# Five bands of 64 places in a graph layer kernel: the sparse rows regrouped, the band offsets made last in an iteration, the root of a tile taken behind the next tile's first sign

## The chip, the cores and the metric

The kernel runs on one core of a Trainium2 chip. The metric is the time of one execution on the device in microseconds (us), the median over runs. Engines are TensorE (PE, its weight loads PEld), VectorE (DVE), ScalarE (ACT), GpSimd (POOL) and SyncE (SP); each works through its own queue in order and waits on semaphores.

## The reference

Two graph layers over 10000 nodes of width 128, with one adjacency matrix `adj` of 10000 x 10000 floats (400 MB), in which about 2 of 10000 entries and the diagonal are not zero:

```
h  = item_feat @ W_item.T + b_item
x1 = layernorm(x + relu(adj @ h + x @ W_user.T + b_user))
d  = sum(adj, axis=1) ** -0.5
A  = d[:, None] * adj * d[None, :]
out = layernorm(x1 + relu(A @ x1 @ W1))
```

## The kernel before, in words

The kernel reads the dense matrix once and finds the non-zero entries on the way. There are 79 row tiles of 128 rows (NT); a tile comes in four pieces of 128 x 2500 floats, into a ring of seven buffers. All work is one loop over iterations `i`, in which each engine does its part for several tiles at once, written out by hand in each engine's program (`for i in range(ITERS)`): what an engine does first in an iteration, it does first on the chip.

For tile `t` the stages are these.

- Iteration t: ScalarE takes the sign of each piece (L946); TensorE folds the signs with powers of two (`fold`, L710), so that bit masks of 500 columns stand in PSUM.
- Iteration t+1: VectorE finds up to 16 columns for each row (`find`, from L1139) and counts how many of them lie at or above each band's threshold (`cs_all`, L1168); it also reads the tile's diagonal (`own_diagonal`, L1114), which frees a piece. At the end of its iteration TensorE makes the places of the rows' entries within the bands (`offsets`, L719 to L723).
- Iteration t+2: VectorE makes step masks (`row_steps`, L1126 to L1132), TensorE turns them into one entry per partition (`entry_fields`, L729), VectorE reads off column, row and value index (`entries`, L1176 to L1195). GpSimd then gathers the values from `adj` and the rows from `item` (`gather_items`, L636 to L646), by indirect DMAs of 128 rows each.
- Iteration t+3: VectorE masks the values and builds scatter matrices (`scatter`, L1202, L1207).
- Iterations t+4 to t+7: TensorE multiplies them into a sum (`aggregate`, L738), VectorE adds the diagonal (L1217), TensorE projects, VectorE makes residual and variance (`residual`, L1222 to L1226), ScalarE takes the roots of variance and degree (`sq`, L1015), VectorE normalizes (`norm`, L1231, L1232), TensorE multiplies by W1, ScalarE scales (L960) and stores y (L955).

The columns are cut into five bands by the limits `ENDS`, in tiles. Before, four bands have 64 places per tile, and two tiles share one chunk of 128 places; the last band (`WIDE`, the columns of the first 28 tiles) has 128 places for each tile. A tile so has three chunks to gather (CH = 3), of which two are half its own. For the second layer the y rows are gathered by chunks (`gather_y`, L612): 79 of the wide band and 40 for each of the four others, 239 in all. A chunk can be gathered as soon as the y of its band are stored; the planner at the top of the function (`early`, `early_sums`) hands out up to five such early chunks per iteration while the adjacency still streams. For these VectorE builds matrices (`scatter2`, L1258), TensorE multiplies (`sum_chunks`, L797), VectorE adds the products into `zacc` (`add_sums`, L1266, L1270). 183 chunks are early, in 209 sums. The 56 others come behind the loop, band 0 (the columns of the last tiles) last; then VectorE and ScalarE do the second layer norm by groups of eight tiles, and SyncE stores.

What orders the part around the change: in TensorE's iteration i stand four folds of tile i, between them the later stages of older tiles, and at the end `sum_chunks(i - 1)` and `offsets(i - 1)`. In VectorE's stand `own_diagonal(i - 1)`, `row_steps(i - 2)`, `norm(i - 6)`, `add_sums(i - 2)`, the early matrices, `find(i - 1)`, `entries(i - 2)`, `scatter(i - 3)`, `add_diagonal(i - 4)`, `residual(i - 5)`. In ScalarE's stand the four signs with copies between them, and behind the fourth the root of tile i - 5.

## Time and profile before

| what | number |
|---|---|
| median of three runs | 1315.95 us (1312.88 to 1316.54) |
| profiled execution, its own time | 1312.53 us |
| its span from the first to the last instruction | 1310.9 us |
| VectorE busy | 1035.4 us (79%) |
| TensorE busy | 904.3 us (69%) |
| ScalarE busy | 891.5 us (68%) |
| GpSimd busy | 742.8 us (57%) |
| DMA | 443.03 MB, mean 338 GB/s |

The span has two parts. While the matrix streams, the DMA engines move around 400 GB/s; this lasts for some 33 of the 40 slices of the page. Then follows a tail in which they move 20 to 110 GB/s and the late chunks are gathered, multiplied and normalized. A share of busy time over the whole span mixes both.

### The profile page before, as it was taken

Reading aid. Unit: us, or ns where it says so; the run is one execution under the profiler, and the core shown is the slowest. Engines: PE = TensorE matmul, PEld = TensorE weight load, DVE = VectorE, ACT = ScalarE, POOL = GpSimd, SP = SyncE. Lnnn points to the kernel's source line nnn. Section 1 sums busy time; section 2 is a strip of 40 time slices with the busy share of each in tenths; the row PEclk is TensorE's granted clock in tenths of the full one; section 3 lists DMA queues with packets and bytes.
Section 4 is the critical chain, followed back from the end, with each engine's and each line's share of the span. In section 5 each row is a group of like instructions: output and inputs, shape, how many; then the busy total and the mean of one; then the engine's idle time right before and its main releaser. Section 6 shows DMA issues by size and latency. Waiting matters only on the chain. (4 is left out here: it accounts for less than half of the span.)

```text
span 1310.9 us, 20968 instructions
## 1 busy us (share of the span) xinstructions
PE 904.3 (69%) x4587; PEld 528.9 (40%) x4587; DVE 1035.4 (79%) x5383; ACT 891.5 (68%) x1288; POOL 742.8 (57%) x912
## 2 busy tenths in 40 slices
PE   3667766677766666767667767767876787858653
PEld 1234444333333333444434434434444444435442
DVE  3587787887877777888888888988899798764796
ACT  5777787877877777667887678777777777411144
POOL 1335435445354445775566757576675677566774
PEclk9688788877778898787988889887889888565555
DMA  9999999999999999999999999999999997101143
GB/s 381 405 409 408 366 400 405 391 403 409 408 386 402 395 392 391 357 367 398 403 403 388 401 379 388 397 402 405 376 397 395 394 369 225 27 20 34 41 112 88
DMA packets 111476, 443.03 MB, mean 338 GB/s; under 512 B 23664, under 2 KB 64164, under 8 KB 71348
## 3 DMA queue, kind: packets, MB, share of 16 engines
q1 hardware_dynamic: 66004, 410.46, 78.5%
q0 software_dynamic: 22816, 20.92, 5.6%
q10 hardware_dynamic: 22528, 10.25, 2.8%
q8 instruction: 43, 0.70, 0.2%
q14 instruction: 85, 0.70, 0.1%
HBM read 441.75 MB, written 10.24 MB: 345 GB/s over the span
## 5 line engine op out<-in xcount | busy, mean ns | idle before, releaser
L946 ACT ACTIVATE signs<-arena 128x2500 bf16<-128x2500 f32 (+1 forms) x316 | 721.2, 2283 | 67.9 <-DMA arena<-in_adj_dram 55.8
L710 PE MATMUL bank<-signs,pow 128*128 128x500 bf16 (+1 forms) x1580 | 490.1, 451 | 318.5 <-ACT signs L946 316.3
L710 PEld LDWEIGHTS bank<-signs,pow 128*128 128x128 bf16 (+1 forms) x1580 | 155.4, 111 | 530.7 <-ACT signs L946 373.2
L646 POOL DMA_INDIRECT G<-in_L_gnn_item_feat_dram,jall x237 | 237.5, 1002 | 72.2 <-issue 71.9
L642 POOL DMA_INDIRECT vraw<-in_adj_dram,vix x237 | 228.0, 962 | 68.7 <-issue 64.5
L636 POOL TENSOR_TENSOR vix<-rel,tile_base 128x3 uint32<-128x3 uint32 x79 | 15.3, 194 | 290.7 <-DVE vall L1202 252.8
L612 POOL DMA_INDIRECT Gy<-y_scratch,jpair x145 | 146.2, 1008 | 47.3 <-issue 41.4
L1015 ACT ACTIVATE sq<-agg 128x2 f32<-128x2 f32 x79 | 16.0, 202 | 193.0 <-DVE agg L1226 192.7
L612 POOL DMA_INDIRECT Gy<-y_scratch,jall x78 | 78.1, 1002 | 61.1 <-PE bank L797 31.8
L797 PE MATMUL bank<-Gy,My 64*128 64x128 f32 (+1 forms) x576 | 82.8, 333 | 17.4 <-DMA Gy<-y_scratch,jpair 11.5
L738 PEld LDWEIGHTS bank<-G,M 128*128 128x128 f32 x474 | 83.4, 238 | 17.5 <-issue 7.9
L797 PEld LDWEIGHTS bank<-Gy,My 64*128 64x128 f32 (+1 forms) x576 | 64.0, 218 | 43.1 <-issue 31.1
L1217 DVE SCALAR_TENSOR_TENSOR agg<-own,diag,bank 128x129 f32<-128x129 f32 x79 | 27.5, 348 | 68.0 <-PE bank L738 67.9
L738 PE MATMUL bank<-G,M 128*128 128x129 f32 x474 | 80.8, 316 | 0.0
L1207 DVE TENSOR_SCALAR M<-iota_e,rall,vall 128x128 f32<-128x128 f32 x237 | 69.5, 354 | 3.7 <-DVE vall L1202 0.6
L1126 DVE CAST fields<-bank 128x21 bf16<-128x21 f32 x79 | 13.9, 176 | 66.0 <-PE bank L723 64.4
L1139 DVE TENSOR_REDUCE low_all<-bank 128x1 f32<-128x500 f32 x79 | 52.8, 669 | 13.3 <-PE bank L710 13.3
L946 ACT ACTIVATION_READ_ACCUMULATOR signs<-arena 128x1 f32 (+1 forms) x316 | 59.0, 187 | 0.0
L966 ACT ACTIVATE arena<-arena,sq 128x128 f32<-128x128 f32 x79 | 31.7, 402 | 38.5 <-ACT arena L960 38.5
L1024 ACT ACTIVATE arena<-arena 128x128 f32<-128x128 f32 x79 | 32.5, 482 | 34.8 <-DVE arena L1393 34.8
L765 PE MATMUL bank<-WuT,xT 128*128 128x128 f32 x158 | 50.2, 410 | 0.0
L764 PE MATMUL bank<-bias,rs 2*128 2x128 f32 x158 | 46.9, 384 | 0.0
(179 smaller groups left out, 1824.1 us busy)
## 6 DMA issues: line engine op xcount, KB each, us to landing
arena<-in_adj_dram SPq DMA_DIRECT2D x312, 1250.0 KB, 16.3
own<-in_L_gnn_item_feat_dram ACTq DMA_DIRECT2D x78, 64.0 KB
y_scratch<-arena ACTq DMA_DIRECT2D x78, 64.0 KB, 8.1
arena<-in_x_dram SPq DMA_DIRECT2D x9, 512.0 KB, 16.2
out_dram<-arena SPq DMA_DIRECT2D x18, 256.0 KB, 2.4
vraw<-in_adj_dram,vix POOLq DMA_INDIRECT x237
G<-in_L_gnn_item_feat_dram,jall POOLq DMA_INDIRECT x237
Gy<-y_scratch,jpair POOLq DMA_INDIRECT x145, 4.7
```

What stands on the lines that cost most here:

```text
L612: pool.indirect_dma_start(into, None, y_dram[0:known, :], bass.IndirectOffsetOnAxis(ap=index, axis=0), bounds_check=known - 1, oob_is_err= ...
L642: pool.indirect_dma_start(vraw[r][:, q:q + 1], None, adj_flat, bass.IndirectOffsetOnAxis(ap=vix[r][:, q:q + 1], axis=0)).then_inc(s_vg[r], 16)
L646: pool.indirect_dma_start(G[r][:, q, 0:D], None, item, bass.IndirectOffsetOnAxis(ap=jall[:, t * CH + q:t * CH + q + 1], axis=0), bounds_ch ...
L710: last = nc.tensor.matmul(psM[t % 2][:, 0:CW], pow2[0:n, blk, :], src[0:n, j * CW:(j + 1) * CW], start=(blk == 0), stop=(blk == NB - 1))
L738: last = nc.tensor.matmul(psG, M[t % 2][:, q, :], G[r][:, q, :], start=(q == 0), stop=(q == CH - 1))
L764: nc.tensor.matmul(psZ, rs2[:, :], bias2[:, 0:D], start=True, stop=False)
L765: nc.tensor.matmul(psZ, xT[t % 2][:, :], WuT[:, :], start=False, stop=False)
L797: return nc.tensor.matmul(into, tables[h, :], gathered[h, :], start=first, stop=last)
L946: nc.scalar.activation(signs[k % SIGN_RING][0:n, :], piece[k % ADJ_RING][0:n, :], ACT.Sign, accum_out=sgn_all[0:n, t, p:p + 1]).then_inc(s ...
L1024: nc.scalar.activation(zacc[:, t, :], xall[:, t, :], ACT.Identity, bias=nmr2[:, t:t + 1], scale=rstd2[:, t:t + 1]).then_inc(s_o, 1)
L1139: nc.vector.tensor_reduce(low_all[:, t:t + 1], m, AX_X, ALU.min)
L1207: last = nc.vector.tensor_scalar(M[t % 2][:, q, :], iota_e[:, :], rall[:, c:c + 1], vall[:, c:c + 1], ALU.is_equal, ALU.mult)
```

## The change

All five bands now have 64 places, and each has 40 chunks that two tiles share: 200 in all. The band of the first columns (`FIRST`) is gathered once per two tiles already in the first layer: when the second tile of a pair is listed (`closes(t)`), VectorE copies the first one's half into its lists, GpSimd gathers the shared values and rows (`vraw_p`, `Gp`) ahead of the tile's own two chunks, and VectorE builds one shared matrix `Mp` (`scatter_shared`), whose halves `aggregate` uses for the one and the other tile. A row at the limit of a full band may be moved to the next band: TensorE counts the ranks in the bands (`ranks`), VectorE shifts the limits (`move_rows`, behind `entries`), and only then TensorE makes the offsets, with the bands' totals beside them. ScalarE's root of tile i - 6 stands behind the first sign of iteration i; VectorE's `norm(i - 6)` stands behind the sums and matrices of the early chunks. By the planner 154 chunks are early, in 274 sums, and 46 late.

```diff
-    ENDS = (28, 40, 53, 65, NT)
+    ENDS = (18, 32, 49, 63, NT)
...
+    def closes(t):
+
+        return t % 2 == 1 or t == NT - 1
...
 # GpSimd, gather_items(t)
+                n, k = (3 if closes(t) else 2), t // 2
...
+                if n == 3:
+
+                    pool.wait_ge(s_valp, max(k - 1, 0))
+                    pool.indirect_dma_start(vraw_p[k % 2][:, :], None, adj_flat,
+                                            bass.IndirectOffsetOnAxis(ap=vix[r][:, 2:3], axis=0)
+                                            ).then_inc(s_vgp[k % 2], 16)
+                    pool.wait_ge(s_agg, max(2 * k - 2, 0))
+                    pool.indirect_dma_start(Gp[k % 2][:, 0:D], None, item,
...
-                for q in range(CH):
+                for q in range(2):
                     pool.indirect_dma_start(vraw[r][:, q:q + 1], None, adj_flat,
...
 # TensorE
+            def ranks(t):
+
+                pe.wait_ge(s_codes, t + 1)
+                pe.wait_ge(s_idx, t)
+                nc.tensor.matmul(psUpto, upto[:, :], cs_all[:, t, 2:NS], start=True, stop=False)
+                nc.tensor.matmul(psUpto, nupto[:, :], cs_all[:, t, 1:NBD], start=False, stop=True).then_inc(s_rank, 1)
+
             def offsets(t):
 
-                pe.wait_ge(s_codes, t + 1)
+
+                pe.wait_ge(s_move, t + 1)
                 pe.wait_ge(s_idx, t)
...
+                nc.tensor.matmul(psTot, ones_m[:, :], ends, start=True, stop=False)
+                nc.tensor.matmul(psTot, nones_m[:, :], starts, start=False, stop=True)
...
 # TensorE, aggregate(t)
-                for q in range(CH):
-                    last = nc.tensor.matmul(psG, M[t % 2][:, q, :], G[r][:, q, :],
-                                            start=(q == 0), stop=(q == CH - 1))
-                last.then_inc(s_agg, 1)
+                for q in range(2):
+                    nc.tensor.matmul(psG, M[t % 2][:, q, :], G[r][:, q, :], start=(q == 0), stop=False)
+                pe.wait_ge(s_Mp, k + 1)
+                pe.wait_ge(s_Gp[k % 2], 16 * (k // 2 + 1))
+                nc.tensor.matmul(psG, Mp[k % 2][h, :], Gp[k % 2][h, :], start=False, stop=True).then_inc(s_agg, 1)
...
                 if i >= 1:
                     sum_chunks(i - 1)
                 if live(i - 1):
+                    ranks(i - 1)
                     offsets(i - 1)
...
 # ScalarE
                 if live(i):
                     sign(i, 0)
+                if live(i - 6):
+                    t = i - 6
+                    act.wait_ge(s_var, t + 1)
+                    act.wait_ge(s_x1, max(t - 1, 0))
+                    nc.scalar.activation(sq[t % 2][:, :], agg[t % 2][:, D:D + 3:2], ACT.Sqrt).then_inc(s_std, 1)
...
                 if live(i):
                     sign(i, 3)
-                if live(i - 5):
-                    t = i - 5
-                    act.wait_ge(s_var, t + 1)
-                    act.wait_ge(s_x1, max(t - 1, 0))
-                    nc.scalar.activation(sq[t % 2][:, :], agg[t % 2][:, D:D + 3:2], ACT.Sqrt).then_inc(s_std, 1)
...
 # VectorE
+            def move_rows(t):
+
+
+                dve.wait_ge(s_rank, t + 1)
+                link(nc.vector.tensor_tensor(in_band[:, :], cs_all[:, t, 2:NS], cs_all[:, t, 1:NBD], ALU.subtract))
+                link(nc.vector.scalar_tensor_tensor(out=moved[:, :], in0=psUpto, scalar=float(HALFP), in1=in_band[:, :],
+                                                    op0=ALU.is_gt, op1=ALU.mult))
+                nc.vector.tensor_tensor(cs_all[:, t, 1:NBD], cs_all[:, t, 1:NBD], moved[:, :], ALU.add).then_inc(s_move, 1)
...
 # VectorE, entries(t)
+                    nc.vector.tensor_tensor(valid[r][h, 0:n], entry_no[h, 0:n], psTot[h, b:NBD:2], ALU.is_lt)
+                    link(nc.vector.tensor_tensor(slot[h, 0:n], entry_no[h, 0:n],
+                                                 psF[h, 1 + b:2 + b + (n - 1) * (NF + 2):NF + 2], ALU.subtract))
...
-                link(nc.vector.tensor_tensor(valid[r][:, :], code[:, :], band_floor[t % 2][:, :], ALU.is_gt))
...
+                    h, of = half(FIRST, t - 1), (t - 1) * CH + 2
+                    nc.vector.tensor_copy(jall[h, t * CH + 2:t * CH + 3], jall[h, of:of + 1])
+                    nc.vector.tensor_copy(rall[h, t * CH + 2:t * CH + 3], rall[h, of:of + 1])
+                    nc.vector.tensor_copy(valid[r][h, 2:3], valid[(t - 1) % RING][h, 2:3])
+                    nc.vector.tensor_copy(rel[r][h, 2:3], rel[(t - 1) % RING][h, 2:3]).then_inc(s_idx, 1)
...
+            def scatter_shared(t):
+
+                r, k, c = t % RING, t // 2, t * CH + 2
+                dve.wait_ge(s_vgp[k % 2], 16 * (k // 2 + 1))
+                dve.wait_ge(s_idx, t + 1)
+                nc.vector.tensor_tensor(vall[:, c:c + 1], vraw_p[k % 2][:, :], valid[r][:, 2:3], ALU.mult).then_inc(s_valp, 1)
+                dve.wait_ge(s_valp, k + 1)
+                dve.wait_ge(s_agg, max(2 * k - 2, 0))
+                nc.vector.tensor_scalar(Mp[k % 2][:, :], iota_e[:, :], rall[:, c:c + 1], vall[:, c:c + 1],
+                                        ALU.is_equal, ALU.mult).then_inc(s_Mp, 1)
...
                     row_steps(i - 2)
-                if live(i - 6):
-                    norm(i - 6)
                 if i >= 2 and early[i - 2]:
                     add_sums(i - 2)
                 for c in early[i - 1] if i >= 1 else []:
                     dve.wait_ge(s_L2, max(c - (MRING - 1), 0))
                     scatter2(c, M2[c % MRING][:, :], s_M2)
+                if live(i - 6):
+                    norm(i - 6)
+                if live(i - 3) and closes(i - 3):
+                    scatter_shared(i - 3)
                 if live(i - 1):
                     find(i - 1)
                 if live(i - 2):
                     entries(i - 2)
+                if live(i - 1):
+                    move_rows(i - 1)
```

How the instructions now stand is shown at three places; in the rows `bank` is PSUM, and the names in brackets are the semaphores that an instruction waits for.

VectorE from the end of `entries` (`rel`) to the variance (the last `agg`), in a tile of the middle of the stream, before:

```order
L1195 SCALAR_TENSOR_TENSOR rel<-bank,col 128x3 [waits vector_steps]
L1202 TENSOR_TENSOR vall<-vraw,valid 128x3 [waits indices_ready,values_gathered0]
L1207 TENSOR_SCALAR M<-iota_e,rall,vall 128x128 [waits aggregate_ready,values_masked]
L1207 TENSOR_SCALAR M<-iota_e,rall,vall 128x128 x2
L1217 SCALAR_TENSOR_TENSOR agg<-own,diag,bank 128x129 [waits aggregate_transposed,std_ready,own_rows_landed2,aggregate_ready]
L1222 SCALAR_TENSOR_TENSOR res<-bank,arena 128x128 [waits z_ready]
L1224 BN_STATS stats<-res 128x6 [waits vector_steps]
L1225 BN_AGGR agg<-stats 128x2 [waits vector_steps]
L1226 TENSOR_SCALAR agg<-agg 128x1 [waits vector_steps]
```

The same stretch now:

```order
L1239 SCALAR_TENSOR_TENSOR rel<-bank,col 128x3 [waits vector_steps]
L1157 TENSOR_TENSOR in_band<-cs_all 128x4 [waits ranks_in_bands_ready]
L1158 SCALAR_TENSOR_TENSOR moved<-bank,in_band 128x4 [waits vector_steps]
L1160 TENSOR_TENSOR cs_all<-cs_all,moved 128x4 [waits vector_steps]
L1260 TENSOR_TENSOR vall<-vraw,valid 128x2 [waits indices_ready,values_gathered0]
L1265 TENSOR_SCALAR M<-iota_e,rall,vall 128x128 [waits aggregate_ready,values_masked]
L1265 TENSOR_SCALAR M<-iota_e,rall,vall 128x128
L1286 SCALAR_TENSOR_TENSOR agg<-own,diag,bank 128x129 [waits aggregate_transposed,std_ready,own_rows_landed2,aggregate_ready]
L1291 SCALAR_TENSOR_TENSOR res<-bank,arena 128x128 [waits z_ready]
L1293 BN_STATS stats<-res 128x6 [waits vector_steps]
L1294 BN_AGGR agg<-stats 128x2 [waits vector_steps]
L1295 TENSOR_SCALAR agg<-agg 128x1 [waits vector_steps]
```

Three instructions and a wait for the ranks came in, and one of three matrices went.

VectorE at the front of an iteration, from the step masks to `find` (`low_all`), before, in an iteration with four early chunks and no sums:

```order
L1129 TENSOR_TENSOR steps_m<-iota_e,bank 128x2x64 x2
L1132 TENSOR_TENSOR steps_m<-iota_e,bank 128x128
L1231 RECIPROCAL scales<-sq 128x2 [waits std_ready]
L1232 TENSOR_SCALAR arena<-res,agg,scales 128x128 [waits vector_steps]
L1258 TENSOR_SCALAR My<-iota_e,rpair,vpair 128x128 [waits pair_lists_merged,chunks_multiplied] x4
L1139 TENSOR_REDUCE low_all<-bank 128x1 [waits signs_folded3]
```

And now, in one with eight sums (`arena<-arena,bank`), four early chunks and a pair that closes:

```order
L1169 TENSOR_TENSOR steps_m<-iota_e,bank 128x3x64
L1169 TENSOR_TENSOR steps_m<-iota_e,bank 128x2x64
L1340 TENSOR_TENSOR arena<-arena,bank 128x128 [waits chunks_summed,chunks_multiplied]
L1340 TENSOR_TENSOR arena<-arena,bank 128x128 [waits chunks_summed] x7
L1328 TENSOR_SCALAR My<-iota_e,rpair,vpair 128x128 [waits pair_lists_merged,chunks_multiplied] x4
L1300 RECIPROCAL scales<-sq 128x2 [waits std_ready]
L1301 TENSOR_SCALAR arena<-res,agg,scales 128x128 [waits vector_steps]
L1274 TENSOR_TENSOR vall<-vraw_p,valid 128x1 [waits indices_ready,shared_values_gathered0]
L1277 TENSOR_SCALAR Mp<-iota_e,rall,vall 128x128 [waits aggregate_ready,shared_values_masked]
L1178 TENSOR_REDUCE low_all<-bank 128x1 [waits signs_folded3]
```

The normalization moved behind sums and matrices, and the shared value with its matrix came in ahead of `find`.

ScalarE around the root `sq`, before:

```order
L1008 COPY x1T<-bank 128x128 [waits x1_multiplied]
L946 ACTIVATE signs,sgn_all<-arena 128x2500 [waits signs_folded0,adj_landed6]
L1015 ACTIVATE sq<-agg 128x2 [waits x1_ready,variance_ready]
L946 ACTIVATE signs,sgn_all<-arena 128x2500 [waits signs_folded1,adj_landed0]
L960 ACTIVATE arena<-bank,scales 128x128 [waits x1_ready,x1_multiplied]
```

And now:

```order
L1043 COPY x1T<-bank 128x128 [waits x1_multiplied]
L976 ACTIVATE signs,sgn_all<-arena 128x2500 [waits signs_folded0,adj_landed6]
L976 ACTIVATE signs,sgn_all<-arena 128x2500 [waits signs_folded1,adj_landed0]
L1016 ACTIVATE sq<-agg 128x2 [waits x1_ready,variance_ready]
L990 ACTIVATE arena<-bank,scales 128x128 [waits x1_ready,x1_multiplied]
```

The root moved behind one more sign, the first of the next tile.

## Rows read from the trace of the kernel before

**Rows 1.** The page's first line.

```profile
span 1310.9 us, 20968 instructions
```

**Rows 2.** Table by stages: busy us (instructions) by engine, granted clock, DMA share, GB/s.

```profile
core 0: us, PE busy (x) PEld busy (x) DVE busy (x) ACT busy (x) POOL busy (x), PEclk, DMA share, GB/s
400.00:500.00 100.00, 68.62 (x350) 39.36 (x348) 77.98 (x422) 77.86 (x109) 47.81 (x61) 0.87 0.99 393
800.00:900.00 100.00, 71.00 (x411) 42.11 (x409) 86.30 (x453) 77.19 (x107) 66.23 (x79) 0.90 1.02 400
```

**Rows 3.** Waits: engine, line, waited for: us in total, times, longest us.

```profile
ACT sq L1015 <- DVE agg L1226: 192.7, 71, 9.7
```

**Rows 4.** Timeline, VectorE, first instruction of `find`: tiles 4, 34 and 77; start, us.

```profile
77.25 0.67 DVE L1139 TENSOR_REDUCE low_all<-bank 128x1 f32<-128x500 f32 x1
...
491.77 0.67 DVE L1139 TENSOR_REDUCE low_all<-bank 128x1 f32<-128x500 f32 x1
...
1123.51 0.66 DVE L1139 TENSOR_REDUCE low_all<-bank 128x1 f32<-128x500 f32 x1
```

**Rows 5.** Timeline, ScalarE: the roots of two tiles in turn, light stage.

```profile
408.13 0.20 ACT L1015 ACTIVATE sq<-agg 128x2 f32<-128x2 f32 x1 [2.90 <-DVE agg L1226]
...
420.10 0.20 ACT L1015 ACTIVATE sq<-agg 128x2 f32<-128x2 f32 x1 [0.65 <-DVE agg L1226]
```

**Rows 6.** Timeline, tail: first and last y gather (86 of them), store of last y.

```profile
1174.61 1.00 POOL L612 DMA_INDIRECT Gy<-y_scratch,jall  x1 [0.30 <-issue]
...
1208.54 0.34 ACTq L955 DMA_DIRECT2D y_scratch<-arena  x1
...
1294.11 0.99 POOL L612 DMA_INDIRECT Gy<-y_scratch,jpair  x1 [0.30 <-issue]
```

**Rows 7.** Timeline, all engines, one tile with eight products, from 1106 on.

```profile
1106.51 0.35 ACT L960 ACTIVATE arena<-bank,scales 128x128 f32<-128x128 f32 x1
...
1113.04 2.29 ACT L946 ACTIVATE signs<-arena 128x2500 bf16<-128x2500 f32 x1
...
1115.48 1.23 PE L710 MATMUL bank<-signs,pow 128*128 128x500 bf16 x5 [0.51 <-ACT signs L946]
...
1116.64 1.16 PE L797 MATMUL bank<-Gy,My 64*128 64x128 f32 x16
...
1117.35 0.86 DVE L1207 TENSOR_SCALAR M<-iota_e,rall,vall 128x128 f32<-128x128 f32 x3
...
1118.12 0.34 DVE L1217 SCALAR_TENSOR_TENSOR agg<-own,diag,bank 128x129 f32<-128x129 f32 x1
...
1119.43 0.20 ACT L1015 ACTIVATE sq<-agg 128x2 f32<-128x2 f32 x1 [4.01 <-DVE agg L1226]
...
1120.90 1.66 DVE L1270 TENSOR_TENSOR arena<-arena,bank 128x128 f32<-128x128 f32 x8
...
1122.48 1.10 DVE L1258 TENSOR_SCALAR My<-iota_e,rpair,vpair 128x128 f32<-128x128 f32 x4
```

**Rows 8.** Timeline, TensorE: a fold and eight products, both at 1.2 GHz.

```profile
1121.96 2.26 PE L710 MATMUL bank<-signs,pow 16*128 16x500 bf16 x5 [3.73 <-ACT signs L946]
...
1136.64 2.08 PE L797 MATMUL bank<-Gy,My 64*128 64x128 f32 x16
```

**Rows 9.** Timeline: `find` to first value gather; a third value gather and its reader.

```profile
842.35 0.67 DVE L1139 TENSOR_REDUCE low_all<-bank 128x1 f32<-128x500 f32 x1
...
849.86 0.15 DVE L1195 SCALAR_TENSOR_TENSOR rel<-bank,col 128x3 uint32<-128x3 f32 x1
...
850.93 0.98 POOL L642 DMA_INDIRECT vraw<-in_adj_dram,vix  x1 [0.32 <-issue]
...
1093.37 0.94 POOL L642 DMA_INDIRECT vraw<-in_adj_dram,vix  x1 [0.31 <-issue]
...
1101.85 0.16 DVE L1202 TENSOR_TENSOR vall<-vraw,valid 128x3 f32<-128x3 f32 x1 [0.86 <-DMA vraw<-in_adj_dram,vix]
```

**Rows 10.** DMA issues, median us to landing: from 800 to 900, from 1150 to 1230.

```profile
Gy<-y_scratch,jpair POOLq DMA_INDIRECT x15, 6.8
...
Gy<-y_scratch,jpair POOLq DMA_INDIRECT x29, 2.7
```

More of the change, by code:

```diff
@@ L118, in in_turn, with known_at @@
-    def in_turn(t, chunks):
-        return sorted((c for c in chunks if t in tiles_of(order[c])), key=lambda c: place(order[c][0], t))
-    units = [(WIDE, t) for t in range(NT)] + [(b, k) for b in range(WIDE) for k in range(NP)]
+        return [t for t in (2 * unit[1], 2 * unit[1] + 1) if t < NT]
+    def known_at(unit):
+        b, last = unit[0], tiles_of(unit)[-1]
+        return last if b == FIRST else merges[merge_of[last]][1] - 1
+    units = [(b, k) for b in range(NBD) for k in range(NP)]
@@ L122, in gnn_kernel @@
     early, early_sums, order = [], [], []
     for i in range(ITERS - 2):
[L124 to L132 removed]
+        options = []
@@ new lines, in gnn_kernel @@
+        for e in range(2):
+            ready = [u for u in units if u not in order and u[0] > 0 and u[0] % 2 == e
+                     and LAST_TILE[u[0]] <= i - 8 and known_at(u) <= i - 8]
+            mates = collections.Counter(u[1] for u in ready)
+            ready.sort(key=lambda u: (-mates[u[1]], u[1], -u[0]))
+            now = []
+            for u in ready:
+                tiles_now = sorted({t for v in now + [u] for t in tiles_of(v)})
+                if len(now) < EARLY and len(tiles_now) <= 2 * LSLOTS:
+                    now.append(u)
+            options.append(sorted(now, key=lambda u: (u[1], u[0])))
@@ L133, in gnn_kernel @@
+        now = max(options, key=len)
         tiles_now = sorted({t for u in now for t in tiles_of(u)})
-        now = number(tiles_now, now)
         early.append([len(order) + n for n in range(len(now))])
         order += now
-        early_sums.append([(t, in_turn(t, early[i])) for t in tiles_now])
+        early_sums.append([(t, [c for c in early[i] if t in tiles_of(order[c])]) for t in tiles_now])
     early += [[], []]
@@ L244, in gnn_kernel @@
         iota_e = sb("iota_e", [P, P])
-        entry_no = sb("entry_no", [P, CH])
-        band_floor = [sb(f"band_floor{b}", [P, CH]) for b in range(2)]
+        entry_no = sb("entry_no", [P, CH + 1])
+        nones_m = sb("nones_m", [P, P], BF16)
+        upto = sb("upto", [P, P], BF16)
+        nupto = sb("nupto", [P, P], BF16)
+        in_band = sb("in_band", [P, NBD - 1])
+        moved = sb("moved", [P, NBD - 1])
         thr_tab = sb("thr_tab", [P, NBD])
-        cap_tab = sb("cap_tab", [P, NBD])
         halves = sb("halves", [P, SLOTS])
@@ L342, in gnn_kernel @@
         s_vix = sem("value_indices_ready")
+        s_rank = sem("ranks_in_bands_ready")
+        s_move = sem("rows_moved")
+        s_vgp = [sem(f"shared_values_gathered{b}") for b in range(2)]
+        s_valp = sem("shared_values_masked")
+        s_Gp = [sem(f"shared_rows_gathered{b}") for b in range(2)]
+        s_Mp = sem("shared_scatter_ready")
         s_vg = [sem(f"values_gathered{b}") for b in range(RING)]
@@ L597, in gather_y @@
                 known = min((LAST_TILE[b] + 1) * P, N)
-                if b == WIDE:
-                    index = jall[:, n * CH + CH - 1:n * CH + CH]
+                if b == FIRST:
+                    last = tiles_of(order[c])[-1]
+                    index = jall[:, last * CH + 2:last * CH + 3]
                 else:
```

144 lines of the change are left out of this document (69 added, 75 removed).

## The prediction

> **What bounds the kernel now.** I read the page first: one span of 1310.9 us [rows 1], in which the adjacency streams by and a tail follows. Then the table by stages: between 400 and 500 us the DMA engines are busy all the time (share 0.99, 393 GB/s) while VectorE is busy 78 of 100 us; between 800 and 900 the DMA share is 1.02 and VectorE is at 86 [rows 2]. The reader is to see two limits close to each other: the stream itself, and a loop of ScalarE, TensorE and VectorE that must pass one tile on before ScalarE may take the next. The waits say which loop: ScalarE stood 192.7 us before the root `sq` for VectorE's variance [rows 3].
>
> The starts of `low_all`, one per tile, give the pace. From tile 4 to tile 34, before any gather of y, 30 tiles take 414.5 us, 13.82 each; from tile 4 to tile 77 it is 73 tiles in 1046.3 us [rows 4]. By the planner's rules 30 of these 73 iterations carry three or more early chunks, so the 43 light ones at 13.82 leave 15.07 for a heavy one.
>
> In the light stage the loop is shorter than the pace. With TensorE at full clock one root follows another in 11.97 us where ScalarE does not wait for data [rows 5]. So light tiles are held by the DMA stream, with the loop close below; heavy ones by VectorE and GpSimd.
>
> The tail belongs to GpSimd. After the last tile's own gathers it issues 86 gathers of y, from 1174.61 to 1294.11 [rows 6], about 1.3 us each with a few stops, and the program ends 17 us after the last one.
>
> **The change, part by part.** *Loop of ScalarE.* The root moves from behind the fourth sign to behind the next tile's first sign, which takes one sign (about 2.4 us) out of the loop. But `move_rows` puts a new wait into VectorE's order between `entries` and `scatter`: it wants `ranks`, which TensorE does only behind the fourth fold and behind the early products. Behind it on VectorE stand scatter, diagonal, residual and the variance, and for the variance the root and the three signs after it wait. The new loop from root to root, at full clock [rows 7]: 0.11 from the root to the y scaling; 6.53 from there to the start of the fourth sign (1106.51 to 1113.04); 2.44 to the fold; 1.16 for the fold; about 0.25 for two small matmuls and their signal (an estimate from 16 matmuls in 1.16); 0.6 for three dependent small instructions (five and the wider diagonal sum take 1.31); 0.8 for the scatter, one of its three matrices gone (0.86 for three); 1.31 from the diagonal to the next root. The sum is 13.20, against 11.97 before. Rather than shortening the loop the change lengthens it by 1.2 us. In a light tile 13.20 still fits under 13.82. In a heavy one eight to ten products stand before `ranks`: 1.16 more at full clock, 2.08 at half [rows 7, 8].
>
> *VectorE's own work per tile.* `move_rows` adds 0.6; the scatter loses 0.29; every second tile adds the shared value and matrix (0.5) and four copies (0.45), so 0.48 per tile; two linked half-width pairs in `entries` cost about what the third `slot` and the old `valid` cost; `steps_m` loses one instruction (0.1). Net +0.7. The sums of early products grow by 45 within the stream (0.21 each), the early matrices shrink by 22 (0.28 each) [rows 7], which nearly cancels.
>
> *The shared gather.* `scatter_shared` of an odd tile stands ahead of `find`, in the iteration right behind its own `entries`; before, a value had a whole iteration to land. GpSimd issues its first gather 0.92 us behind the end of `entries` [rows 9], and a single gather lands 6.8 us after its issue while the stream runs [rows 10]: 7.7 us. VectorE is there sooner. From `entries` to the variance it needs 2.7 (0.6 + 0.8 + 1.31), and from the variance to `scatter_shared` 1.5 (root at 1119.43 to the first sum at 1120.90, [rows 7]), 4.2 in all, or some 5 when `ranks` is late by 0.9. So it stands 2.7 to 3.5 us, with `find`, `entries` and the whole next loop queued behind it. `find` and `entries` take 7.66 (842.35 to 850.01, [rows 9]). Such a tile then takes 5.0 - 0.9 + 0.5 + 7.66 + 2.7 = 15.0, its neighbour 13.2, together 28.2, or 14.1 per tile at full clock. The landing is the least certain price: from below 2.7 us, as in the tail [rows 10], which leaves no stop; from above 8.5, the third gather of a tile (issued 1093.37, waited for until 1101.85, [rows 9]). I take 6.8, since the stream runs then.
>
> The Trainium skill (DMA: Bandwidth & Descriptors, section on the anatomy of one DMA on the SWDGE path) puts a GpSimd transfer at a fixed 2.0 us plus its bytes. The tail's 2.7 is near it and the 6.8 under the stream is not [rows 10]; by the page the stop would be gone, which is a rival below.
>
> *Half clock.* A fold of five matmuls takes 2.26 us at 1.2 GHz, after TensorE stood 3.73 us, against 1.23 at 2.4 GHz [rows 7, 8]; the granted clock of 0.87 to 0.90 [rows 2] says some quarter of the time is at the lower level. In the old loop the third fold and the aggregate lengthen; in the new one two folds and the aggregate between them do, by 2.5 us (an estimate: 1.1 for each fold, 0.3 for the aggregate). In a quarter of the tiles that is 0.6 a tile; where the tile stands for the shared gather it is hidden, and the stream's own slack takes a part, so I take 0.2: a light tile is 14.3. A heavy tile is 15.07 + 0.7 for VectorE's work + 0.2 for stops and clock: 16.0.
>
> *The stream.* By the new limits of the bands 26 of the 73 iterations are heavy (three or more early chunks) and 47 light: 47 x 14.3 + 26 x 16.0 = 1088, against 1046.3: +42. The extra constants at the start cost about 1 us.
>
> *The tail.* 200 chunks instead of 239: 46 late ones instead of 56, and 23 early ones instead of 30 behind the last tile's gathers. That is 17 gathers fewer, 22 us at 1.3 each. GpSimd will stand for the last tile's y, whose store is issued at 1208.54 [rows 6] while 23 gathers end at 1204.5, some 6 us with the landing; in return the few stops that it had on early products have less cause. Bounds: 30 us if the early products also run faster, 8 us if VectorE's statistics become the end. I take 22.
>
> *Sum.* 1312.53 (the profiled execution) + 42 + 1 - 22 = 1333.5. The median of the runs is 1315.95, 3.4 above the profiled one, so the forecast is 1337 us. Its own range is 1318 to 1362: light tiles from 14.0 to 14.7, heavy ones from 15.7 to 16.4.
>
> **The rivals.** *Faster: the waits fall into time that VectorE has.* VectorE idles 22 of 100 us in the light stage [rows 2], and the DMA holds the pace there; if the stops only replace its old ones, light tiles stay at 13.82. Heavy tiles before had GpSimd at 6 + 5 gathers of 1.3 plus 0.7, that is 15.0, and now 5 + 4 or so, 12.5; if it was GpSimd and not VectorE that held them, they stay at 15.1 in spite of the added work. Then 47 x 13.82 + 26 x 15.1 = 1042, 4 less than before, and with the tail the profile is 1287.5, the median 1291. For it: ScalarE's 192.7 us of waiting [rows 3] shows slack in the old order. Against it: the new loop of 13.2 is nearer to the pace than the old one of 12.0. It decides if the shared values land in under 5 us and `ranks` are there when `entries` end.
>
> *No landing stop.* If a single gather of 128 values lands in about 2.7 us also under the stream, 0.92 + 2.7 is less than 4.2 and the stop is nothing; light tiles take 13.9, heavy ones 15.8: 47 x 13.9 + 26 x 15.8 = 1064, +18 + 1 - 22, so 1309.5 and a median of 1313. For it: the tail's rows; against it: values waited for until 8.5 us after issue under the stream [rows 9], though those were third in their queue.
>
> *TensorE falls to the lower clock more often.* TensorE now stands at `offsets` for VectorE and has fewer products between; if half the time is at 1.2 GHz, half the tiles take a loop of 13.2 + 2.5 = 15.7, heavy ones 2.0 more: light 15.0, heavy 16.9, 47 x 15.0 + 26 x 16.9 = 1144, +98, so 1389.5 and a median of 1393. For it: the fold at 2.26 after an idle of 3.73 [rows 8]. The Trainium skill (TensorE: Matmul & The Clock Gate, Part 1, the HAM clock gate) says that the throttled state is the default and activity releases it, which speaks the same way.
>
> **How the numbers follow.** Forecast (about 1337) 0.47; faster (1291) 0.25; no landing stop (1313) 0.13; lower clock (1393) 0.15. About 0.3% (4 us) is what a measurement of this kernel can tell from no change: faster than 1312 is the faster rival and some of the no-stop one, 0.30; within 1312 to 1320 is the rest of it and the forecast's lower edge, 0.08; slower 0.62. The range goes from just below the faster rival to just below the clock's: 1288 to 1390.
>
> **What would show it.** Waits of VectorE at `in_band` for `ranks` and at the shared `vall` for `vraw_p` (2 to 4 us, every second tile) would show the two new stops; `low_all` starts alternating near 13 and 15 us the landing; ScalarE's wait before `sq` should stay, near 2 us per tile. In the tail, 69 gathers of y behind the last tile's own. I am wrong if light tiles still come every 13.8 us, if the shared value lands in under 5 us, or if the tail gives less than 8 us.

## The result: slower by 11%, and the profile after

The changed kernel takes 1463.1 us (1455.9 to 1467.4, four runs) against 1314.4 us (1310.4 to 1316.5, four runs) before. The ratio is 1.1109, 95% interval 1.1077 to 1.1142. The forecast was 1337 us with a range of 1288 to 1390: the sign was right and the size was not.

The page of the kernel after, its first line and the granted TensorE clock in 40 slices (tenths of full speed), answers to [rows 1]:

```profile
span 1465.8 us, 22031 instructions
...
PEclk9577678767777777677766667777766788655555
```

The table by stages of the kernel after (columns as in [rows 2]):

```profile
core 0: us, PE busy (x) PEld busy (x) DVE busy (x) ACT busy (x) POOL busy (x), PEclk, DMA share, GB/s
400.00:500.00 100.00, 76.24 (x359) 43.03 (x358) 73.91 (x406) 65.00 (x91) 41.74 (x52) 0.74 0.87 336
800.00:900.00 100.00, 77.26 (x327) 42.86 (x328) 68.33 (x382) 64.35 (x88) 34.78 (x45) 0.69 0.85 330
```

Against [rows 2], VectorE and ScalarE are less busy, and the DMA share fell from 0.99 and 1.02 to 0.87 and 0.85: the stream no longer holds the pace. TensorE alone is busier, and its granted clock fell from 0.87 and 0.90 to 0.74 and 0.69. Between 800 and 900 it did fewer matmuls (327 against 411) in more busy time: each takes longer.

The starts of the first instruction of `find` in tiles 4, 34, 77 and 78 of the kernel after (the timeline of VectorE) stand against [rows 4]:

```profile
78.14 0.67 DVE L1178 TENSOR_REDUCE low_all<-bank 128x1 f32<-128x500 f32 x1
...
567.63 0.67 DVE L1178 TENSOR_REDUCE low_all<-bank 128x1 f32<-128x500 f32 x1
...
1296.30 0.67 DVE L1178 TENSOR_REDUCE low_all<-bank 128x1 f32<-128x500 f32 x1
...
1317.49 0.67 DVE L1178 TENSOR_REDUCE low_all<-bank 128x1 f32<-128x500 f32 x1
```

From tile 4 to tile 34, the stretch without gathers of y before the change, a tile takes (567.63 - 78.14) / 30 = 16.32 us instead of 13.82. From tile 4 to tile 77 it is 16.69 instead of 14.33: 73 x 2.36 = +172 us. The tail, from the last `find` to the end, takes 1465.8 - 1317.5 = 148.3 us; before it took 1310.9 - 1143.4 = 167.5 us. So the tail gained 19 us and the stream lost 172.

The waits of the kernel after (engine, line, waited for: us in total, times, longest us):

```profile
ACT sq L1016 <- DVE agg L1295: 377.6, 77, 10.8
...
DVE in_band L1157 <- PE bank L745: 285.2, 79, 6.3
...
PE bank L765 <- DVE steps_m L1169: 109.4, 74, 3.1
```

The root's wait for the variance [rows 3] doubled. In front of it stands a new wait: VectorE at `in_band`, the first instruction of `move_rows`, for the ranks, 3.6 us a tile in the mean of 79. And TensorE waits for `steps_m`, which VectorE comes to later.

One tile of the kernel after shows how these are one closed way (timeline of three engines; start, us, engine, line, and in brackets the idle time and what ended it):

```profile
514.75 0.20 ACT L1016 ACTIVATE sq<-agg 128x2 f32<-128x2 f32 x1 [5.01 <-DVE agg L1295]
...
515.74 0.24 PE L765 MATMUL bank<-fields,steps_m 128*128 128x38 bf16 x3 [1.26 <-DVE steps_m L1169]
...
516.22 2.29 ACT L976 ACTIVATE signs<-arena 128x2500 bf16<-128x2500 f32 x1
...
518.65 2.27 PE L736 MATMUL bank<-signs,pow 128*128 128x500 bf16 x5 [2.09 <-ACT signs L976]
520.71 0.42 PE L786 MATMUL bank<-ident,arena 128*128 128x128 f32 x1
...
523.01 2.29 PE L736 MATMUL bank<-signs,pow 128*128 128x500 bf16 x5
...
524.03 2.29 ACT L976 ACTIVATE signs<-arena 128x2500 bf16<-128x2500 f32 x1
...
525.10 1.07 PE L774 MATMUL bank<-G,M 128*128 128x129 f32 x4
...
527.41 1.63 PE L736 MATMUL bank<-signs,pow 128*128 128x500 bf16 x5
...
529.63 0.16 DVE L1157 TENSOR_TENSOR in_band<-cs_all 128x4 f32<-128x4 bf16 x1 [5.27 <-PE bank L745]
...
530.63 1.22 PE L736 MATMUL bank<-signs,pow 128*128 128x500 bf16 x5
...
532.17 0.20 ACT L1016 ACTIVATE sq<-agg 128x2 f32<-128x2 f32 x1 [5.77 <-DVE agg L1295]
```

From root to root this is 17.42 us (11.97 before, [rows 5]): 1.47 from the root to the second sign, 2.43 for that sign, then 10.98 on TensorE from the second fold to the ranks, then 2.54 on VectorE from `in_band` to the next root. In the TensorE part the second and third fold take 2.27 and 2.29, which is 1.2 GHz. The fourth sign ended at 526.3, 1.1 us before its fold started at 527.41: TensorE is late there and not ScalarE. TensorE had stood 1.26 us for `steps_m` and 2.09 us for the sign before the slow folds began. The first fold of the next tile, at 530.63, is at 2.4 GHz again.

That holds for nearly every tile. Of the folds that begin between 100 and 1100 us, 52 of 60 second folds and all 61 third folds took over 2 us; before, it was 24 of 70 and 32 of 70.

In the tail, the last tile's own last gather, the first gather of y behind it, the store of the last y, and the last gather of y (timeline of GpSimd and of ScalarE's queue), against [rows 6]:

```profile
1347.46 1.01 POOL L672 DMA_INDIRECT G<-in_L_gnn_item_feat_dram,jall  x1 [0.30 <-issue]
...
1348.77 1.00 POOL L626 DMA_INDIRECT Gy<-y_scratch,jpair  x1 [0.30 <-issue]
...
1381.69 0.34 ACTq L985 DMA_DIRECT2D y_scratch<-arena  x1
...
1444.88 1.00 POOL L626 DMA_INDIRECT Gy<-y_scratch,jpair  x1 [0.30 <-issue]
```

69 gathers of y stand behind the last own one (86 before).

### The profile page after: what moved, and what is told of

Its sections match the earlier page's. It is cut to its first block and busy times, and to the rows that moved or that the text cites. A ratio compares the mean times of both kernels' runs of the same rounds, so it can differ in the third digit from the quotient of the medians.

```text
span 1465.8 us, 22031 instructions
## 1 busy us (share of the span) xinstructions
PE 1072.7 (73%) x4903; PEld 607.1 (41%) x4903; DVE 1047.1 (71%) x5707; ACT 893.8 (61%) x1288; POOL 629.1 (43%) x809
## 5 line engine op out<-in xcount | busy, mean ns | idle before, releaser
L736 PE MATMUL bank<-signs,pow 128*128 128x500 bf16 (+1 forms) x1580 | 553.6, 498 | 154.6 <-ACT signs L976 154.2
L736 PEld LDWEIGHTS bank<-signs,pow 128*128 128x128 bf16 (+1 forms) x1580 | 185.8, 126 | 380.1 <-ACT signs L976 188.1
L651 POOL TENSOR_TENSOR vix<-rel,tile_base 128x2 uint32<-128x2 uint32 (+1 forms) x79 | 15.1, 191 | 573.2 <-DVE rel L1250 317.0
L672 POOL DMA_INDIRECT G<-in_L_gnn_item_feat_dram,jall x158 | 159.4, 1009 | 48.5 <-issue 47.0
L668 POOL DMA_INDIRECT vraw<-in_adj_dram,vix x158 | 152.1, 962 | 52.3 <-issue 51.7
L765 PE MATMUL bank<-fields,steps_m 128*128 128x38 bf16 x237 | 19.8, 188 | 109.4 <-DVE steps_m L1169 109.4
L834 PE MATMUL bank<-Gy,My 64*128 64x128 f32 x616 | 62.3, 327 | 4.8 <-DMA Gy<-y_scratch,jpair 1.8
L801 PE MATMUL bank<-bias,rs 2*128 2x128 f32 x158 | 62.1, 493 | 0.0
L834 PEld LDWEIGHTS bank<-Gy,My 64*128 64x128 f32 x616 | 50.1, 218 | 25.8 <-issue 22.6
L777 PE MATMUL bank<-Gp,Mp 64*128 64x129 f32 x158 | 54.8, 441 | 0.0
L818 PE MATMUL bank<-W1sb,x1T 128*128 128x128 f32 x158 | 52.9, 430 | 0.4 <-ACT x1T L1043 0.4
## 6 DMA issues: line engine op xcount, KB each, us to landing
arena<-in_x_dram SPq DMA_DIRECT2D x9, 512.0 KB, 13.4
```

The source lines that it names most:

```text
L668: pool.indirect_dma_start(vraw[r][:, q:q + 1], None, adj_flat, bass.IndirectOffsetOnAxis(ap=vix[r][:, q:q + 1], axis=0)).then_inc(s_vg[r], 16)
L672: pool.indirect_dma_start(G[r][:, q, 0:D], None, item, bass.IndirectOffsetOnAxis(ap=jall[:, t * CH + q:t * CH + q + 1], axis=0), bounds_ch ...
L736: last = nc.tensor.matmul(psM[t % 2][:, 0:CW], pow2[0:n, blk, :], src[0:n, j * CW:(j + 1) * CW], start=(blk == 0), stop=(blk == NB - 1))
L777: nc.tensor.matmul(psG, Mp[k % 2][h, :], Gp[k % 2][h, :], start=False, stop=True).then_inc(s_agg, 1)
L801: nc.tensor.matmul(psZ, rs2[:, :], bias2[:, 0:D], start=True, stop=False)
L818: nc.tensor.matmul(psW, x1T[:, :], W1sb[:, :], start=True, stop=True).then_inc(s_W1, 1)
```

## The experiments

Theory A: the new wait ties the variance to TensorE's second half of an iteration. Rival B: the new place of the root and the normalization costs. Rival C: VectorE has too much work per tile. Rival D: TensorE's clock, whatever the order. All ratios are against the kernel before, with 95% intervals.

**The two halves of the change apart.** Bands alone:

```
                 if live(i):
                     sign(i, 0)
-                if live(i - 6):
-                    ... (root)
...
                 if live(i):
                     sign(i, 3)
+                if live(i - 5):
+                    ... (root)
```

with `norm` back ahead of `add_sums`.

> The five bands and the later limits as in the changed kernel, but ScalarE's root stands again behind the fourth sign of its own iteration and VectorE normalizes again ahead of the early sums: only the first half of the change. Theory A (the changed kernel is slow because the variance now waits for the ranks, and the ranks for the fourth fold, so the way from root to root runs through ScalarE's signs and TensorE's second half): with the root one sign later the way from root to root holds four signs again instead of three, so a tile takes 1 to 2.4 us more than the 16.7 of the changed kernel, and the program 1540 to 1640 us. Rival B (the new place of the root and of the normalization is what costs): without it the loss is gone, 1300 to 1380 us. Rival C (VectorE has too much to do per tile): no change, 1440 to 1480 us.

Measured: 1448.9 us, 1.1024 (1.0982 to 1.1067). Both A's number and B's missed; only C's range holds it. The loss is in the bands, but taking the root back did not lengthen a tile as A said.

The other half alone on the kernel before (the same edit the other way round):

> The kernel before, with only ScalarE's root moved behind the next tile's first sign and VectorE's normalization moved behind the early sums and matrices: only the second half of the change. Theory A: without the wait for ranks nothing ties the variance to the fourth fold, light tiles are held by the adjacency stream and heavy ones by VectorE, so within 2% of before, 1295 to 1335 us. Rival B: slower by 60 us or more, above 1370. Rival C says nothing of it but that it is near before.

Measured: 1314.7 us, 0.9989 (0.9972 to 1.0005). B falls: the root's place is worth nothing by itself.

**Without the wait.** Ranks and moved rows are gone, and this kernel leaves the rows beyond 64 of a full band out of its sums.

```
-                    ranks(i - 1)
                     offsets(i - 1)
...
-                pe.wait_ge(s_move, t + 1)
+                pe.wait_ge(s_codes, t + 1)
...
-                if live(i - 1):
-                    move_rows(i - 1)
```

> The changed kernel without the ranks and without moving rows between bands (the limits of the bands stay where the counts put them, and the bound of the fault count is 128 instead of 64, so rows beyond 64 in a band are left out of the sums): the offsets wait for the counts alone. Everything else, the shared gather and the new order too, is there. Theory A: the wait was the cause, light tiles come back to 13.8 to 14.3 us each, and with the tail's 19 us gain the program takes 1290 to 1325 us. Rival C (VectorE's other work, the shared values' landing): 0.6 us of VectorE's work per tile is gone and no more, 1400 to 1440 us. Rival D (TensorE's clock, whatever the order): the granted clock stays near 0.70 and the program above 1400.

Measured: 1285.4 us, 0.9778 (0.9739 to 0.9817). The time is a little below A's range. Of the added work on VectorE only the 0.6 us of `move_rows` is gone, and 178 us of the program went, so C falls for all but that 0.6. The granted clock of the whole program rose from 0.70 to 0.77. The tiles take 13.89 us from 4 to 34, and now the shared value is waited for:

```profile
DVE vall L1273 <- DMA vraw_p<-in_adj_dram,vix: 36.5, 26, 4.6
```

That is the landing stop of the prediction: 1.4 us in 26 of 40 pairs.

**The ranks earlier.** First ahead of the third fold, into spare columns of the fold's own bank, so that they need not wait for the entries of the tile before:

```
+                if live(i - 1):
+                    ranks(i - 1)
                 if live(i):
                     fold(i, 2)
...
-                nc.tensor.matmul(psUpto, upto[:, :], ...
+                nc.tensor.matmul(psM[t % 2][:, CW:CW + NBD - 1], upto[:, :], ...
```

> The changed kernel with the ranks written ahead of the third fold of the iteration instead of behind the fourth (into twelve spare columns of the fold's own bank, which VectorE has read by then, so that they need not wait for the entries before them). All the work is there. Theory A: the ranks are there when VectorE comes to move the rows, the wait of 285 us at in_band falls below 40 us, and the program takes 1295 to 1330 us, perhaps with a new stop at the shared values, 1.5 us a tile, which would make it 1330 to 1400. Rival C: the wait goes but VectorE's work stays, 1400 or more. Rival D (clock): the granted clock stays near 0.70, above 1400.

Measured: 1361.2 us, 1.0341 (1.0300 to 1.0382): inside A's second range, though its largest new stop is not the one that A named. VectorE's wait at `in_band` is gone (0.3 us in all) and the shared values cost 42.5 us, but the waits show that TensorE now stands for the counts, with everything from the third fold on queued behind:

```profile
PE bank L744 <- DVE cs_all L1208: 235.9, 73, 9.6
```

Then ahead of the fourth fold, the same edit at `fold(i, 3)`:

> The changed kernel with the ranks (in the spare columns of the fold's bank, as in the run before) written ahead of the fourth fold instead of the third, so behind the third fold, the aggregate and W1. When the ranks stood ahead of the third fold, TensorE waited 198 us for the counts with 7 us of work queued behind them, up to the offsets, and VectorE then stood 61 us for the offsets at the start of its iteration. Theory A: ahead of the fourth fold only some 2.6 us stand behind the ranks, less than VectorE needs from the counts to its next iteration (5 us), so neither engine waits long: in_band's wait under 60 us, TensorE's wait for the counts under 80 us, and the program within 20 us of the kernel without ranks (1285): 1280 to 1310 us, faster than before. Rival C (the wait for ranks is dear wherever it stands, since the counts are a late result of VectorE's iteration): 1340 to 1380 us.

Measured: 1314.5 us (1305.8 to 1323.0), 0.9989 (0.9958 to 1.0021), just above the expected range. Between 100 and 1100 us `in_band` still waits 83 us, where under 60 were expected, and TensorE's granted clock is 0.78.

**Moving the rows last.**

```
                     entries(i - 2)
-                if live(i - 1):
-                    move_rows(i - 1)
...
                     residual(i - 5)
+                if live(i - 1):
+                    move_rows(i - 1)
```

> The changed kernel with the ranks where they are, behind the fourth fold, but VectorE moves the rows at the end of its iteration, behind the residual and the variance instead of ahead of the scatter. Theory A: the variance, and with it ScalarE's root and signs, no longer wait for the fourth fold; the way through the ranks now goes on to the offsets and VectorE's row steps, where up to 1 us of stop per tile may stay: 1290 to 1350 us. Rival C: the same work in the same iteration, so a wait that only moves: 1420 to 1470 us.

Measured: 1295.3 us, 0.9855 (0.9817 to 0.9892). All the work is there, in the same iteration, and that ends C; only the variance no longer stands behind the wait. Its waits:

```profile
ACT signs L976 <- DMA arena<-in_adj_dram: 133.0, 123, 4.6
...
PE bank L753 <- DVE cs_all L1160: 107.6, 79, 2.2
ACT sq L1016 <- DVE agg L1295: 99.8, 41, 8.5
...
DVE in_band L1157 <- PE bank L745: 29.7, 32, 3.8
```

ScalarE waits for data again, and between 100 and 1100 us the DMA share is 1.00, so the stream holds the pace. From tile 4 to tile 77 a tile takes 14.39 us, against 14.33 before: what the five bands gain lies in the tail. With the root back at its old place:

> The kernel that moves the rows at the end of VectorE's iteration, with ScalarE's root back behind the fourth sign and the normalization back ahead of the early sums. Theory A: once the variance does not wait for the fourth fold, the root's place decides nothing, as in the kernel before (0.9989): 1285 to 1308 us. Rival F (with the root at its old place any kernel of five bands falls into the closed way through two signs and TensorE at 1.2 GHz): 1400 us or more. Rival B: 15 us faster.

Measured: 1315.8 us, 0.9999 (0.9975 to 1.0023), 20 us slower than with the new place and outside what A said. The new place of the root and the normalization is worth 1.5% here; in the kernel before it was worth nothing. What holds these 20 us was not tried by itself.

**The clock by itself.** The changed kernel with work added on TensorE that changes no result:

```
+                if p == 0:
+                    for j in range(BPP):
+                        nc.tensor.matmul(psM[t % 2][:, 0:CW], pow2[0:n, j, :], src[...], start=True, stop=True)
...
                     ranks(i - 1)
+                    filler(i + 1, 4)
                     offsets(i - 1)
```

> The changed kernel in its own order with work added to TensorE that changes no result, to keep its granted clock up: the first fold of a tile is done twice (five matmuls of 128x500 that the next ones overwrite), and four matmuls of 128x384 into the next fold's bank stand between the ranks and the offsets. Theory A with the clock as a part of it: the granted clock rises from 0.70 to 0.85 or more, the second and third fold take 1.2 us instead of 2.2, about 2 us of the 16.7 of a tile go, less some 0.5 us by which the added matmuls delay the offsets: 1330 to 1410 us. Rival D (the clock is the whole cause): 1280 to 1320 us. Rival E (the clock is no part of it, the slow folds lie beside other waits): 1440 to 1520 us.

Measured: 1370.9 us, 1.0438 (1.0370 to 1.0506): inside A's range, at a granted clock of 0.82, below the 0.85 that A named. Doing more work on the engine that is on the path took 92 us off. The trace of this kernel has tiles at either clock in one and the same order. One with its folds at 2.4 GHz:

```profile
462.71 0.20 ACT L1026 ACTIVATE sq<-agg 128x2 f32<-128x2 f32 x1 [4.76 <-DVE agg L1305]
...
466.61 1.23 PE L740 MATMUL bank<-signs,pow 128*128 128x500 bf16 x5 [2.09 <-ACT signs L986]
...
469.19 1.23 PE L740 MATMUL bank<-signs,pow 128*128 128x500 bf16 x5
...
471.78 1.23 PE L740 MATMUL bank<-signs,pow 128*128 128x500 bf16 x5
...
473.09 0.16 DVE L1167 TENSOR_TENSOR in_band<-cs_all 128x4 f32<-128x4 bf16 x1 [0.65 <-PE bank L754]
...
475.59 0.20 ACT L1026 ACTIVATE sq<-agg 128x2 f32<-128x2 f32 x1 [1.60 <-DVE agg L1305]
```

It takes 12.88 us from root to root: 3.90 to the second fold, 6.48 to `in_band`, 2.50 to the root. Each of the three folds starts within 0.2 us of the end of its sign, so ScalarE is the last to arrive here. The next tile, with a second and third fold of 2.26 and 2.23 us, takes 15.91. Of the tiles between 100 and 1100 us, heavy ones included, the 20 with both these folds at 2.4 GHz take 13.4 us at the median (12.9 to 16.3), the 14 with both over 2 us take 16.3 (15.3 to 17.8).

The largest case came from putting the root back in the kernel with the ranks ahead of the fourth fold:

> The kernel of the ranks ahead of the fourth fold, with ScalarE's root back behind the fourth sign and the normalization back ahead of the early sums: tells what the second half of the change is worth once the wait for ranks is out of the way. Moving the root alone made no difference to the kernel before (0.9989), and taking it back made the changed kernel 1% faster. Theory A: the stream and VectorE hold the pace, so within 8 us of the kernel with the ranks ahead of the fourth fold. Rival B (the new place of the root costs): 10 to 20 us faster. Rival F (the new place gains): 10 us or more slower.

Measured: 1474.1 us, 1.1217 (1.1185 to 1.1248): A and B missed. F's "10 us or more slower" has the direction and nothing of the size: 160 us lie between two places of one root of 0.2 us and the normalization that follows it. Its timeline, one tile:

```profile
409.68 0.20 ACT L1046 ACTIVATE sq<-agg 128x2 f32<-128x2 f32 x1 [5.43 <-DVE agg L1296]
...
412.21 1.61 PE L736 MATMUL bank<-signs,pow 128*128 128x500 bf16 x5 [3.65 <-ACT signs L977]
...
415.92 2.27 PE L736 MATMUL bank<-signs,pow 128*128 128x500 bf16 x5 [1.19 <-ACT signs L977]
...
420.28 2.29 PE L736 MATMUL bank<-signs,pow 128*128 128x500 bf16 x5
...
424.28 0.16 DVE L1158 TENSOR_TENSOR in_band<-cs_all 128x4 f32<-128x4 bf16 x1 [5.37 <-PE bank L745]
...
426.77 0.20 ACT L1046 ACTIVATE sq<-agg 128x2 f32<-128x2 f32 x1 [5.37 <-DVE agg L1296]
```

17.09 us from root to root: 6.24 to the second fold, 8.36 on TensorE to `in_band`, 2.49 to the root. TensorE stands 3.65 us ahead of the first fold (2.1 to 3.8 in the tiles between 100 and 1100 us) and then runs the second and third fold at 1.2 GHz, as in 54 of 59 tiles there. The same kernel with the first fold done twice and `filler(i + 1, 10)` behind the offsets:

> The slow kernel with the ranks ahead of the fourth fold and the root at its old place (1474 us), with added work on TensorE that changes no result: the first fold done twice, and ten matmuls of 128x384 behind the offsets, where TensorE stood 3.65 us a tile for the first sign. Its trace shows one closed way of 17.1 us: root, two signs and the y scaling 6.2, from the second fold to the ranks 8.1 with nearly every fold at 1.2 GHz, ranks to root 2.7. Theory A with the clock: from the second fold to the ranks takes 5.0 to 5.5 us at 2.4 GHz, so a tile takes 14.2 to 14.6 and the program 1290 to 1350 us; if only half of the tiles keep the clock, 1350 to 1400. Rival B (it is the root's place and not the clock): stays above 1440 us.

Measured: 1295.1 us, 0.9855 (0.9828 to 0.9882). The same rows:

```profile
410.93 0.20 ACT L1056 ACTIVATE sq<-agg 128x2 f32<-128x2 f32 x1 [2.91 <-DVE agg L1306]
...
413.46 1.23 PE L736 MATMUL bank<-signs,pow 128*128 128x500 bf16 x5 [1.40 <-ACT signs L987]
...
417.07 1.23 PE L740 MATMUL bank<-signs,pow 128*128 128x500 bf16 x5 [0.79 <-ACT signs L987]
...
419.65 1.23 PE L740 MATMUL bank<-signs,pow 128*128 128x500 bf16 x5
...
422.24 0.16 DVE L1168 TENSOR_TENSOR in_band<-cs_all 128x4 f32<-128x4 bf16 x1 [1.06 <-PE bank L749]
...
424.74 0.20 ACT L1056 ACTIVATE sq<-agg 128x2 f32<-128x2 f32 x1 [2.56 <-DVE agg L1306]
```

13.81 us: 6.14, 5.17, 2.50. Only the TensorE part changed, by 3.19 of the 3.28 us, and with it 179 us of the program went. VectorE's wait at `in_band` fell from 281.7 us in all to 66.9. The table by stages of the filled kernel (columns as in [rows 2]) has the stream back at its pace:

```profile
400.00:500.00 100.00, 82.11 (x503) 45.61 (x501) 82.66 (x455) 76.14 (x107) 42.46 (x55) 1.00 1.00 390
```

Two controls. The kernel before, filled in the same way (six matmuls behind the offsets):

> A control: the kernel before, with the same kind of added work on TensorE as in the filled run (the first fold of a tile done twice, and six matmuls of 128x384 behind the offsets into the next fold's bank; no result changes). In the kernel before a quarter of the folds run at 1.2 GHz, but the way from root to root does not hold the pace, the adjacency stream does. Theory A: the granted clock rises, and the time stays within 1.5% of before, 1296 to 1336 us, or a little more where the added work delays something. Rival D (the clock is a price wherever it falls, whether TensorE is on the path or not): 40 us or more faster, under 1275 us.

Measured: 1309.6 us, 0.9958 (0.9939 to 0.9977), granted clock 0.90 instead of 0.79. And the kernel that moves the rows last, with four matmuls between the ranks and the offsets:

> The kernel that moves the rows at the end of VectorE's iteration (1295 us), with four matmuls of 128x384 between the ranks and the offsets, where TensorE stands 1.4 us a tile for the moved rows. Theory A: the stream holds the pace there too (DMA share 1.00), so the clock is worth little: 1285 to 1300 us. Rival D: 20 us or more faster.

Measured: 1291.3 us, 0.9817 (0.9796 to 0.9839), the lowest median of the kernels that do all the work. D falls in its general form: in these two kernels, where TensorE is not on the path that holds the pace, a higher clock is worth 0.4%.

So the cause takes two things together. The wait for ranks closes a way from root to root through TensorE: without it (1285 us) or with the variance ahead of it (1295 us) the loss is gone at a granted clock of 0.77. And at 1.2 GHz that way is longer than the stream's pace: in the kernel with the ranks ahead of the fourth fold and the old root the wait stayed in place, and at 2.4 GHz the loss was gone (1474 to 1295 us). Each holds the other: without the wait the clock rose from 0.70 to 0.77, and with the clock raised the wait at `in_band` fell to a quarter. In the changed kernel's own order the filling raised the clock to 0.82 only and brought back 92 of 149 us. A whole run of that order at 2.4 GHz was not made; its tiles at that clock, 13.4 us at the median, stand below the 14.33 that a tile took before.

It also explains the first experiment, by its trace: with the root at its old place in the bands alone, four signs lie on the way from root to root, and that way is too long even with the second and third fold at 2.4 GHz: the 19 such tiles between 100 and 1100 us take 15.3 us at the median (15.1 to 16.4). The extra sign was there as A said; but TensorE's idle time moved ahead of the first fold, all 61 first folds then ran at 1.2 GHz and only 9 of 61 third ones, and the two nearly cancel. That these two amounts make up the whole 14 us between the kernels was not tried by itself.

## Why the prediction was wrong

*What bounded the kernel before:* right. The stream did, with the loop close below; adding clock to the kernel before brought 0.4%.

*The loop of ScalarE:* right in its mechanism and at full clock. The forecast named the wait at `in_band` and the root behind it, and summed 13.20 us along the fourth sign; the filled kernel's tile at 2.4 GHz takes 12.88 along that way. At 1.2 GHz another way is the last to arrive, TensorE from the second fold on: in the changed kernel's tile the fourth sign had ended 1.1 us before.

*Half clock:* this is the step that failed, in both of its factors. It took a quarter of the tiles at the lower clock, from the granted clock before [rows 2], and kept 0.2 of the 0.6 us for slack; measured is nearly every tile (52 of 60 second folds, 61 of 61 third ones). The granted clock of before was carried over into an order that changes when TensorE stands. And it priced such a tile at 2.5 us (two folds and the aggregate): in the tile shown TensorE's part took 10.98 us against 6.48 in the filled kernel's tile, 4.5 more, as the transposes, the projection, W1 and a part of the fourth fold lie on the same way; between the filled kernel's medians, 16.3 and 13.4, it is 2.8. The share of the tiles was the larger miss: with the prediction's own 15.7 us in every light tile and 17.7 in every heavy one its sum would come to 1447. A light tile came out at 16.32 instead of 14.3, the stream at +172 instead of +42. The rival of the lower clock had the mechanism, with 0.15 of the chance, but took only half of the tiles: 1393. The Trainium skill (TensorE: Matmul & The Clock Gate, the section on HAM oscillation) tells of a kernel whose engine waits in every step and starts every step throttled; the folds of 2.27 and 2.29 us behind idle times of 1.26 and 2.09 us in the tile shown agree with it.

*VectorE's own work, +0.7 us:* no run speaks against it. With all of it, and the rows moved last, the program takes 1295 us.

*The shared gather:* wrong for the changed kernel. VectorE waited for a shared value once, 1.9 us, as the wait for ranks stands ahead and gives the value time to land. With that wait taken away the stop is there, 36.5 us in 26 times, 1.4 us each instead of 2.7 to 3.5. In these 26 the value was read 5.7 us after the start of its gather at the median (5.2 to 6.5), against the 6.8 that was taken from [rows 10]. The forecast added two stops of which one covers the other.

*The tail:* right, 19 us instead of 22, with 69 gathers behind the last own one as expected. *The constants*, 1 us: tile 4's `find` starts 0.9 us later. *The forecast's own range* is added up wrongly: its light and heavy tiles give 1315 to 1366 and not 1318 to 1362; the measured time lies above both.

*What was to show it:* the wait at `in_band` was seen, the wait at the shared `vall` was not; the starts did not alternate near 13 and 15 us; ScalarE's wait before the root did not stay but doubled.

## What to carry to other kernels

When a change adds a wait that closes a loop through TensorE, price the loop with every matmul on it at both clocks, and ask in which tiles the new order makes TensorE stand; the granted clock of the old order does not carry over. Put a late, small step that only the next iteration needs (here the moved rows) behind the work that feeds the loop (here the variance): that alone turned 11% slower into 1.5% faster. And of several new stops on one engine in one iteration only what the last of them leaves over may be added.

## What the runs showed of the hardware

Matmuls with no use made the program faster: 92 us in the changed kernel, 179 us in the slow one of the last experiments (1474.1 to 1295.1), where the granted clock of the whole program rose from 0.70 to 0.94. In the kernel before, where the stream holds the pace, they were worth 0.4%, with the clock at 0.90 instead of 0.79. In the tile shown of the filled slow kernel TensorE still stood 1.40 us before the first fold and 0.79 us before the second, and the folds behind took 1.23 us; in the tile without filling, with 3.65 and 1.19 us, the second one took 2.27 us.
